# A gated cross-attention and routed-experts block: mask rows by DMA for one-row tiles, and another order of VectorE's small operations

## The chip, the cores and the metric

The kernel runs on one core of a Trainium2 chip. The metric is the device time of one execution in microseconds (us); smaller is better. A core has TensorE (PE), VectorE (DVE), ScalarE (ACT), GpSimd (POOL) and SyncE (SP), which run their own instruction streams and meet at semaphores, and DMA queues that SP, ACT and POOL feed. "PEld" in the rows is TensorE's loading of weights, which overlaps its matmuls.

## The reference

64 batches of 128 tokens with 128 channels; each batch has a context of 77 rows with 96 channels.

```python
x = x + tanh(g_xattn[0]) * xattn(layernorm(x), ctx, mask, Wq, Wk, Wv, Wo)
x = x + tanh(g_ffn[0]) * ffn(layernorm(x), Wg, W11, W12, W2)

# xattn: 16 heads of 8 channels
scores = einsum('bhid,bhjd->bhij', q, k) * 8 ** -0.5
scores = where(mask[:, None, None, :], scores, -finfo.max)
out = (softmax(scores) @ v) @ Wo
# ffn: 8 experts of 128 -> 256 -> 128, the two with the highest gate are used
gate_scores = softmax(x @ Wg); topk_scores, topk_idx = top_k(gate_scores, 2)
fused = gate * sigmoid(gate) * value        # gate = x @ W11[e], value = x @ W12[e]
out = sum_k topk_scores[k] * (fused @ W2)[topk_idx[k]]
```

The mask is one row of 77 flags for each batch, the same for all heads and all tokens.

## The kernel before

The work has three stages. The first goes over the 64 batches: layer norm, cross-attention, the second layer norm, the gate, and a scatter of every token's row to its two experts in DRAM (`expert_in`), by indirect DMAs of GpSimd. The second goes over 135 tiles of 128 rows of single experts, and the third adds the results to `x`. The change lies in the first stage.

**The first stage is a software pipeline written by hand.** `run(engine, attend, step)` calls an engine's `step(s)` for steps -4 to 71; steps 12 to 55 are a hardware loop of four steps a turn (UNROLL is 4). In a step every engine does one piece for each of several batches: `s.has(k)` asks if batch (step + k) exists, and `need(engine, s, semaphore)` waits for what another engine did. `par` and `slot` pick one of two and one of four buffers. So the order within an engine is that of the code, and the engines are held together by these waits alone.

**TensorE** in a step (lines 777 to 876): the scores of batch s (first the mask, L788, then twelve matmuls, L793: four groups of four heads, each in its own 32 rows of the array, in three parts that make up the precision), values, keys and queries of batch s+2 (L802 to L805), transposes of the probabilities of batch s-1 (L816, L824) and of the normed output `onorm` of batch s-2 (L827), transposes of two layer norms (L836, L839), probabilities times values of batch s-1 (L850, L855), the output projection of batch s-2 (L867), the gate and the counts for the routing (L869, L874). Before L816 it waits for `onorm_done` of VectorE.

The mask is an accumulated term of the scores: `mask_b` holds, on all 128 partitions, -3.4e38 for a masked column and 0 else, and `first_b` is a weight matrix whose first row is one and the rest zero. So each L788 is a matmul with 128 rows, of which one counts:

```python
pe.matmul(ps_s[:, g, 0:SW], first_b[:, :], bias.to_broadcast([P, HPG, M]), start=True, stop=False)
```

There are four in a step, one for each group, 308 columns each.

**VectorE** in a step: adds the attention's output to `x` (L912, waits for L874 of the step before by `wo_done`), copies the gate's sums (L920), then small operations (`dest`, the rows to scatter to, L930; `bn_stats` L933 and L941; the best eight gates L936; the reciprocal L946), then `onorm` (L959), statistics (L963, L965), the indices of the best gates (L970), the negative mean and the variance (L975, L976), `pick` (L983), then the maxima of the scores (L990), the subtraction (L998), and the splitting of keys and queries (L1010, L1013, and L329 by `spread_keys`).

**GpSimd** in a step: L329 (by `spread_keys`, the low part of the keys) and L632 (values spread over heads), then, behind a wait for L976, L639 and L642 (the layer norms' scales), L648 to L661 (counts and rows of the routing), and two indirect DMAs (L665), which wait for `dest`. The DMAs come from step 8 on.

**SyncE** issues the loads of weights and of `x` at the start, in one queue: `wk`, `wv`, `wq`, `x` in five pieces, `wo`, `wg`, then two loads of 1 MB (L526, L527) and eight of 128 KB (L529) of the experts' weights, which the second stage needs, and then seven stores of a padding row (L533). After that it waits for the table of tiles.

## Time and profile before

| | |
|---|---|
| median of 3 runs | 731.53 us (729.45 to 731.6) |
| the profiled execution | 729.68 us, span 727.9 us |
| TensorE busy | 628.5 us (86% of the span) |
| TensorE weight loads busy | 584.8 us (80%) |
| VectorE busy | 577.1 us (79%) |
| ScalarE busy | 427.2 us (59%) |
| GpSimd busy | 505.8 us (69%) |
| first mask matmul of step 0, of step 63 | at 18.3 us, at 422.0 us |

The profiled execution is 1.85 us below the median of the runs, and 1.78 us longer than its own span. Times within the trace count from the span's start. The first stage reaches to about 470 us; busy shares are averages over the three stages.

### The profile page before, as it was taken

How to read it: one execution, taken by the hardware profiler on the slowest of the kernel's cores; microseconds unless marked ns; L12 is line 12 of the kernel's file. 1: busy time of each engine (PE TensorE's matmuls, PEld its weight loads, DVE VectorE, ACT ScalarE, POOL GpSimd, SP SyncE). 2: the span in 40 equal slices, each digit the busy share in tenths (PEclk: the TensorE clock that was granted, in tenths of full speed). 3: DMA queues.
4: the chain of work that ended last, by engine and by line, in shares of the span. 5: the costliest groups of instructions: out<-in, count | busy, mean ns of one | idle time of the engine just before them, and what ended most of it. 6: DMA issues, size and time to landing. Idle time of an engine off the chain costs nothing. (4 is left out here: it accounts for less than half of the span.)

```text
span 727.9 us, 21559 instructions
## 1 busy us (share of the span) xinstructions
PE 628.5 (86%) x5915; PEld 584.8 (80%) x5916; DVE 577.1 (79%) x1889; ACT 427.2 (59%) x1052; POOL 505.8 (69%) x973
## 2 busy tenths in 40 slices
PE   3999999999999999999999982099999999999300
PEld 2799999999999999999999882099999999998300
DVE  4688999999999999999999953557787778666377
ACT  5467777777777777777777652134444444444064
POOL 5533777877777777777787766538888888878500
PEclk9999999999999999999999985589999999999755
DMA  8900111111111111111111000223333333322099
GB/s 228 293 18 18 36 38 35 37 39 39 35 35 36 35 39 39 39 35 35 33 39 35 24 19 28 63 68 90 91 87 87 87 88 89 88 81 84 28 353 339
DMA packets 60552, 54.76 MB, mean 75 GB/s; under 512 B 9262, under 2 KB 51059, under 8 KB 60513
## 3 DMA queue, kind: packets, MB, share of 16 engines
q1 hardware_dynamic: 44224, 30.18, 14.5%
q0 software_dynamic: 8416, 17.06, 7.0%
q10 hardware_dynamic: 7872, 7.06, 3.4%
q8 instruction: 18, 0.29, 0.2%
q14 instruction: 22, 0.17, 0.1%
HBM read 32.01 MB, written 22.71 MB: 75 GB/s over the span
## 5 line engine op out<-in xcount | busy, mean ns | idle before, releaser
L665 POOL DMA_INDIRECT expert_in<-pay,dest x128 | 130.2, 1018 | 53.2 <-issue 52.4
L410 POOL DMA_INDIRECT expert_out<-ye,to x135 | 137.0, 1015 | 31.1 <-POOL to L406 18.2
L447 PE MATMUL ps_s<-xeT,w1e 128*128 128x128 f32 x1080 | 145.8, 279 | 1.4 <-issue 1.1
L447 PEld LDWEIGHTS ps_s<-xeT,w1e 128*128 128x128 f32 x1080 | 132.9, 194 | 3.9 <-issue 3.2
L850 PE MATMUL ps_ao<-vbd,probT 128*128 128x54 f32 x1024 | 124.2, 276 | 0.0
L850 PEld LDWEIGHTS ps_ao<-vbd,probT 128*128 128x128 f32 x1024 | 121.3, 195 | 1.2
L426 ACT ACTIVATE sg<-ps_s 128x256 f32<-128x256 f32 x135 | 51.7, 383 | 90.3 <-PE ps_s L447 90.3
L491 DVE TENSOR_TENSOR ff<-sg,ps_s 128x256 f32<-128x256 f32 x135 | 56.9, 421 | 54.8 <-ACT sg L426 40.8
L998 DVE TENSOR_TENSOR prob<-ps_s,smax 128x1024 f32<-128x1024 f32 (+1 forms) x128 | 96.4, 794 | 2.2
L721 ACT ACTIVATE vkq<-ps_t 128x461 f32<-128x461 f32 x64 | 35.6, 557 | 103.1 <-PE ps_t L805 98.1
L990 DVE TENSOR_REDUCE smax<-ps_s 128x16 f32<-128x1232 f32 x64 | 91.5, 1430 | 2.3 <-PE ps_s L793 2.3
L715 ACT ACTIVATE prob<-prob 128x1232 f32<-128x1232 f32 x64 | 77.9, 1217 | 0.1
L505 DVE TENSOR_SCALAR w1e<-w_s 128x512 f32 x135 | 72.8, 540 | 4.9 <-PE ps_s L447 3.4
L639 POOL TENSOR_TENSOR rstd<-vare,neg_half 128x2 f32<-128x2 f32 x71 | 50.6, 713 | 29.5 <-DVE vare L976 29.2
L329 POOL TENSOR_TENSOR kbd<-kq_low,khead 128x308 fp32r<-128x308 f32 x64 | 46.5, 727 | 24.5 <-DVE kq_low L1013 23.2
L788 PE MATMUL ps_s<-mask_b,first_b 128*128 (+1 forms) x256 | 45.8, 301 | 1.6 <-ACT q_high L737 1.6
L406 POOL TENSOR_TENSOR to<-xe,no_row 128x1 uint32<-128x1 uint32 x135 | 33.1, 245 | 16.7 <-DVE ye L498 14.1
L458 PE MATMUL ps_ao<-w_s,ff 128*128 x272 | 42.3, 278 | 0.5 <-DVE ye L498 0.5
L724 ACT ACTIVATE probT<-ps_ao 128x512 f32<-128x512 f32 x64 | 37.9, 593 | 6.2 <-PE ps_ao L816 6.2
L816 PE MATMUL ps_ao<-ident,prob 128*128 128x128 f32 x256 | 39.0, 276 | 2.7 <-DVE onorm L959 2.7
L458 PE MATMUL ps_bw<-w_s,ff 128*128 x268 | 40.9, 276 | 0.0
L855 PE MATMUL ps_ao<-vbd,probT 104*128 104x72 f32 x256 | 40.5, 282 | 0.0
(152 smaller groups left out, 1586.5 us busy)
## 6 DMA issues: line engine op xcount, KB each, us to landing
xe<-expert_in SPq DMA_DIRECT2D x135, 66.0 KB
yk<-expert_out SPq DMA_DIRECT2D x32, 256.0 KB, 6.0
ctxT<-in_ctx ACTq DMA_DIRECT2D x64, 96.0 KB
out<-x_all SPq DMA_DIRECT2D x16, 256.0 KB, 5.9
expert_out<-ye,to POOLq DMA_INDIRECT x135
w_s<-in_L_ffn_W SPq DMA_DIRECT2D x2, 1024.0 KB, 11.0
expert_in<-pay,dest POOLq DMA_INDIRECT x128, 2.4
w_s<-in_L_ffn_W SPq DMA_DIRECT2D x8, 128.0 KB, 6.0
```

The source lines that it names most:

```text
L410: pool.indirect_dma_start(out=expert_out[:, :], out_offset=bass.IndirectOffsetOnAxis(ap=to[:, s.slot(-3), :], axis=0), in_=ye[:, s.slot(-3 ...
L426: act.activation(sg[:, s.par(0), :], ps_h[:, s.slot(0), 0:I], ACT.Silu).then_inc(silu_done, 1)
L447: last = pe.matmul(ps_h[:, s.slot(0), c * P:(c + 1) * P], w1e[:, s.slot(0), c * P:(c + 1) * P], xeT[:, s.slot(0), :], start=True, stop=True)
L458: last = pe.matmul(ps_y[s.par(0)][:, 0:D], ff[:, s.slot(-2), c * P:(c + 1) * P], w2_s[:, bass.ds(e, 1), c, :].rearrange("p a n -> p (a n)" ...
L491: dve.tensor_tensor(out=ff[:, s.slot(0), :], in0=sg[:, s.par(0), :], in1=ps_h[:, s.slot(0), I:2 * I], op=ALU.mult).then_inc(f_done, 1)
L505: dve.tensor_scalar(out=w1e[:, s.slot(2), :], in0=w1_s[:, bass.ds(e, 1), :].rearrange("p a n -> p (a n)"), scalar1=1.0, scalar2=None, op0= ...
L639: pool.tensor_tensor(out=rstd[:, k, :], in0=vare[:, k, :], in1=neg_half[:, :], op=ALU.pow).then_inc(rstd_done, 1)
L665: pool.indirect_dma_start(out=expert_in[:, :], out_offset=bass.IndirectOffsetOnAxis(ap=dest[:, s.par(-8), c:c + 1], axis=0), in_=pay[:, s. ...
L715: act.activation(prob[:, s.par(-1), :], prob[:, s.par(-1), :], ACT.Exp).then_inc(exp_done, 1)
L850: pe.matmul(ps_o[:, :, 2 * c * VW:2 * (c + 1) * VW], probT[:, c * P:(c + 1) * P], vb[:, 0, 2 * c:2 * c + 2, :].rearrange("p h d -> p (h d) ...
L990: dve.tensor_reduce(out=smax[:, s.par(0), :].rearrange("p (g h) -> p g h", g=GROUPS), in_=sc, axis=AX_X, op=ALU.max).then_inc(max_done, 1)
L998: last = dve.tensor_tensor(out=part, in0=sc[:, :, :, lo:hi], in1=top.to_broadcast([P, GROUPS, HPG, hi - lo]), op=ALU.subtract)
```

## The change

The mask no longer goes through 128-row matmuls. `mask_b` stays as it is, but for every batch a DMA of SyncE copies the batch's 77 values from partitions 0, 32, 64 and 96 of `mask_b` to the same partitions of a small buffer `mrow` with four slots. TensorE's mask matmuls then read one row each, at the first row of each group's 32 rows, with a row of ones as weights. The copies are issued four steps ahead, each behind the scores of the batch that used the slot before, and stand in SyncE's stream behind the loads and ahead of the padding stores. On VectorE the reciprocal and one `bn_stats` move ahead of `dest`, and `onorm` names more waits. `dest` has four buffers instead of two, and so its wait for a scatter goes two steps further back. GpSimd loses two fills of `first_b` (its count of `const_pool` shrinks by two).

```diff
--- before.py
+++ after.py
@@ -114,7 +114,7 @@
         mask_u8 = sb("mask_u8", [P, NB * M], U8)
         mask_b = sb("mask_b", [P, NB, M], BF16)
         ones_b = sb("ones_b", [P, P], BF16)
-        first_b = sb("first_b", [P, P], BF16)
+        mrow = sb("mrow", [P, UNROLL, M], BF16)
         band = sb("band", [P, HEADS])
         khead = sb("khead", [P, HPG])
         vhead = sb("vhead", [P, 2, HEADS])
...
@@ -528,6 +529,15 @@
                 for e in range(E):
                     sp.dma_start(w2_s[:, e, :, :], w2[e, :, :].rearrange("(c i) h -> i c h", c=IC)).then_inc(s_wffn, 16)
 
+
+                def step(s):
+                    if s.has(4):
+                        need(sp, s, sc_done)
+                        src = mask_b[0:P:GR, bass.ds(s.n(4), 1), :] if s.looped else mask_b[0:P:GR, s.n(4):s.n(5), :]
+                        sp.dma_start(mrow[0:P:GR, s.slot(4), :], src.rearrange("p a m -> p (a m)")).then_inc(s_mrow[s.slot(4)], 16)
+                sp.wait_ge(mask_done, 1)
+                run(sp, attend, step)
+
                 sp.wait_ge(s_pad, 1)
                 for k in range(TILES_PAD):
                     sp.dma_start(expert_in[E * SLOTS + k * P:E * SLOTS + (k + 1) * P, :], padrow[:, :]).then_inc(s_tail, 16)
...
@@ -769,7 +777,6 @@
                         pe.wait_ge(s_w, 3 * 16)
                         pe.wait_ge(wk_scaled, 1)
                     if s.at(0):
-                        pe.wait_ge(mask_done, 1)
                         pe.wait_ge(const_pool, VALUES)
                         pe.wait_ge(s_wo, 2 * 16)
                     if s.at(6):
...
@@ -782,10 +789,12 @@
                         need(pe, s, kl_done, -1)
                         need(pe, s, qh_done, -1)
                         need(pe, s, sub_done, -1)
-                        bias = mask_b[:, bass.ds(s.n(0), 1), :] if s.looped else mask_b[:, s.n(0):s.n(1), :]
+                        pe.wait_ge(s_mrow[s.slot(0)], (s.turn(0) + 1) * 16)
 
                         for g in range(GROUPS):
-                            pe.matmul(ps_s[:, g, 0:SW], first_b[:, :], bias.to_broadcast([P, HPG, M]), start=True, stop=False)
+                            r = g * GR
+                            pe.matmul(ps_s[:, g, 0:SW], ones_b[r:r + 1, :],
+                                      mrow[r:r + 1, s.slot(0), :].unsqueeze(1).to_broadcast([1, HPG, M]), start=True, stop=False)
 
                         for q_part, k_part in ((0, 0), (0, 1), (1, 0)):
                             for g in range(GROUPS):
...
@@ -920,42 +929,40 @@
                     dve.tensor_copy(out=lrt[:, s.par(0), :, :].rearrange("p a e -> p (a e)"), in_=ps_bw[:, D:D + 3 * E]).then_inc(wo_taken, 1)
 
                     need(dve, s, m8_kept, -2)
+                    if s.has(-2):
+
+                        need(dve, s, pv_done, -1)
+                        o = ps_ao[:, 0:HEADS * VW].rearrange("p (h d) -> p h d", d=VW)
+                        dve.reciprocal(out=rden[:, s.par(0), :], in_=o[:, :, HD]).then_inc(rden_done, 1)
+                    if s.has(4):
+
+                        if not s.looped and s.n(4) in XC[1:3]:
+                            dve.wait_ge(s_x[XC.index(s.n(4))], 16)
+                        dve.bn_stats(out=bnst[:, s.par(0), 0, :], in_=rows(x_all, s, 4)).then_inc(bn1_done, 1)
                     need(dve, s, wo_taken)
                     if s.has(-8):
 
                         need(dve, s, prow_done, -1)
-                        if s.looped or s.has(-10):
-                            dve.wait_ge(scat[s.slot(-10)], (s.turn(-10) + 1) * (TOPK * 16))
+                        if s.looped or s.has(-12):
+                            dve.wait_ge(scat[s.slot(-12)], (s.turn(-12) + 1) * (TOPK * 16))
                         with nc.allow_low_precision(reason="one term is not zero, a whole number below 2 ** 24"):
-                            dve.tensor_reduce(out=dest[:, s.par(-8), :], in_=prow[:, s.par(-8), :, :], axis=AX_X,
+                            dve.tensor_reduce(out=dest[:, s.slot(-8), :], in_=prow[:, s.par(-8), :, :], axis=AX_X,
                                               op=ALU.add).then_inc(dest_done, 1)
                     if s.has(-3):
                         dve.bn_stats(out=bnst[:, s.par(0), 1, :], in_=rows(x_all, s, -3)).then_inc(bn2_done, 1)
                     if s.has(-6):
 
                         dve.max(out=m8[:, s.par(-6), :], in_=lrt[:, s.par(0), 0, :]).then_inc(max8_done, 1)
+                    if s.has(-2):
+                        need(dve, s, rden_done)
                     if s.has(4):
-
-                        if not s.looped and s.n(4) in XC[1:3]:
-                            dve.wait_ge(s_x[XC.index(s.n(4))], 16)
-                        dve.bn_stats(out=bnst[:, s.par(0), 0, :], in_=rows(x_all, s, 4)).then_inc(bn1_done, 1)
-                    if s.has(-2):
-
-                        need(dve, s, pv_done, -1)
-                        o = ps_ao[:, 0:HEADS * VW].rearrange("p (h d) -> p h d", d=VW)
-                        dve.reciprocal(out=rden[:, s.par(0), :], in_=o[:, :, HD]).then_inc(rden_done, 1)
+                        need(dve, s, bn1_done)
+                    if s.has(-3):
+                        need(dve, s, bn2_done)
                     if s.has(-6):
                         need(dve, s, pick_done, -2)
-                    if not s.has(-2):
-                        if s.has(4):
-                            need(dve, s, bn1_done)
-                        if s.has(-3):
-                            need(dve, s, bn2_done)
-                        if s.has(-6):
-                            need(dve, s, max8_done)
+                        need(dve, s, max8_done)
                     if s.has(-2):
-
-                        need(dve, s, rden_done)
                         dve.tensor_tensor(out=onorm[:, s.par(-2), :, :], in0=o[:, :, 0:HD],
                                           in1=rden[:, s.par(0), :].unsqueeze(2).to_broadcast([P, HEADS, HD]),
                                           op=ALU.mult).then_inc(onorm_done, 1)
```

SyncE's stream around the edit, before; names are buffers, `w_s` the experts' weights:

```order
L527 DMA w_s<-in_L_ffn_W 128x8x256
L529 DMA w_s<-in_L_ffn_W 128x2x128 x8
L533 DMA expert_in<-padrow 128x132 [waits s_pad]
L533 DMA expert_in<-padrow 128x132 x6
L536 TENSOR_LOAD eint [waits s_tab]
```

And of the change, where lines are numbered anew; the last rows shown are one of the four copies of the hardware loop and the end:

```order
L528 DMA w_s<-in_L_ffn_W 128x8x256
L530 DMA w_s<-in_L_ffn_W 128x2x128 x8
L537 DMA mrow<-mask_b 4x77 [waits mask_done]
L537 DMA mrow<-mask_b 4x77 x3
L537 DMA mrow<-mask_b 4x77 [waits sc_done] x12
L537 ISA [waits sc_done]
L537 DMA mrow<-mask_b 4x77
L537 DMA mrow<-mask_b 4x77 [waits sc_done] x4
L543 DMA expert_in<-padrow 128x132 [waits s_pad]
```

The 64 copies stand between the experts' weights and the padding stores; the first four, of batches 0 to 3, wait for the mask alone.

VectorE's stream in one step of the hardware loop, before:

```order
L912 SCALAR_TENSOR_TENSOR x_all<-ps_bw,gains,x_all 128x128 [waits wo_done]
L920 COPY lrt<-ps_bw 128x24 [waits next_done,wo_done]
L930 TENSOR_REDUCE dest<-prow 128x2 [waits prow_done,scat2,wo_taken,m8_kept]
L933 BN_STATS bnst<-x_all 128x6
L936 MAX m<-lrt 128x8
L941 BN_STATS bnst<-x_all 128x6
L946 RECIPROCAL rden<-ps_ao 128x16 [waits pv_done]
L959 TENSOR_TENSOR onorm<-ps_ao,rden 128x128 [waits rden_done,pick_done]
L963 BN_AGGR mv<-bnst 128x2
```

And of the change, the same step:

```order
L921 SCALAR_TENSOR_TENSOR x_all<-ps_bw,gains,x_all 128x128 [waits wo_done]
L929 COPY lrt<-ps_bw 128x24 [waits next_done,wo_done]
L936 RECIPROCAL rden<-ps_ao 128x16 [waits pv_done,m8_kept]
L941 BN_STATS bnst<-x_all 128x6
L949 TENSOR_REDUCE dest<-prow 128x2 [waits scat0,prow_done,wo_taken]
L952 BN_STATS bnst<-x_all 128x6
L955 MAX m<-lrt 128x8
L966 TENSOR_TENSOR onorm<-ps_ao,rden 128x128 [waits pick_done,bn2_done,max8_done,bn1_done,rden_done]
L970 BN_AGGR mv<-bnst 128x2
```

The same eight operations stand ahead of the aggregates, `onorm` still last among them; the waits for the copy (`wo_taken`) and for the reciprocal (`rden_done`) now have two and four operations between them and what they wait for, and the last operation ahead of `onorm` is the maximum, for which it waits.

## Rows read from the trace of the kernel before

**Rows 1.** Busy times by stretch: us, PE, PEld, DVE, ACT, POOL, granted clock, DMA.

```profile
214.00:240.00 26.00, 26.00 (x266) 23.85 (x265) 24.21 (x88) 19.54 (x45) 20.29 (x41) 1.00 0.13 36
```

**Rows 2.** Timeline of PEld, one step: start us, us, engine, line, operation, tiles.

```profile
217.88 0.39 PEld L788 LDWEIGHTS ps_s<-mask_b,first_b 128*128 128x128 bf16 x4
218.52 0.30 PEld L793 LDWEIGHTS ps_s<-kbd,q_high 32*128 32x128 f32 x8 [0.26 <-issue]
218.78 0.19 PEld L793 LDWEIGHTS ps_s<-kbd,kq_low 32*128 32x128 f32 x4
...
220.03 0.47 PEld L816 LDWEIGHTS ps_ao<-ident,prob 128*128 128x128 f32 x4
...
224.19 0.12 PEld L874 LDWEIGHTS ps_bw<-pick,ones_b 128*128 128x128 bf16 x2
224.24 0.39 PEld L788 LDWEIGHTS ps_s<-mask_b,first_b 128*128 128x128 bf16 x4
```

**Rows 3.** Timeline of DVE, a step earlier, the same columns.

```profile
205.45 0.35 DVE L912 SCALAR_TENSOR_TENSOR x_all<-ps_bw,gains,x_all 128x128 f32 x1 [0.20 <-PE ps_bw L874]
205.72 0.17 DVE L920 COPY lrt<-ps_bw 128x24 f32<-128x24 f32 x1
205.93 0.17 DVE L930 TENSOR_REDUCE dest<-prow 128x2 uint32<-128x16 f32 x1
...
206.47 0.24 DVE L946 RECIPROCAL rden<-ps_ao 128x16 f32<-128x16 f32 x1
206.82 0.29 DVE L959 TENSOR_TENSOR onorm<-ps_ao,rden 128x128 f32<-128x128 f32 x1
...
207.30 0.34 DVE L975 TENSOR_SCALAR neg_mean<-mv 128x2 f32<-128x2 f32 x1
207.56 0.15 DVE L976 TENSOR_SCALAR vare<-mv 128x2 f32<-128x2 f32 x1
...
211.81 0.35 DVE L912 SCALAR_TENSOR_TENSOR x_all<-ps_bw,gains,x_all 128x128 f32 x1 [0.16 <-PE ps_bw L874]
```

**Rows 4.** Timeline of POOL in the same step and the next.

```profile
206.96 0.64 POOL L632 TENSOR_TENSOR vbd<-vkq,vhead 128x256 f32<-128x256 f32 x1
207.79 0.72 POOL L639 TENSOR_TENSOR rstd<-vare,neg_half 128x2 f32<-128x2 f32 x1 [0.18 <-DVE vare L976]
...
213.37 0.62 POOL L632 TENSOR_TENSOR vbd<-vkq,vhead 128x256 f32<-128x256 f32 x1
```

**Rows 5.** Timeline of DVE, then POOL, in step 60, behind the hardware loop.

```profile
405.20 0.17 DVE L975 TENSOR_SCALAR neg_mean<-mv 128x2 f32<-128x2 f32 x1
405.28 0.60 DVE L976 TENSOR_SCALAR vare<-mv 128x2 f32<-128x2 f32 x1
...
405.20 0.64 POOL L632 TENSOR_TENSOR vbd<-vkq,vhead 128x256 f32<-128x256 f32 x1
405.95 0.72 POOL L639 TENSOR_TENSOR rstd<-vare,neg_half 128x2 f32<-128x2 f32 x1
```

**Rows 6.** Timeline of PEld: steps 0 and 63.

```profile
18.34 0.65 PEld L788 LDWEIGHTS ps_s<-mask_b,first_b 128*128 128x128 bf16 x4 [1.03 <-issue]
19.48 0.50 PEld L793 LDWEIGHTS ps_s<-kbd,q_high 32*128 32x128 f32 x8 [0.50 <-issue]
...
422.03 0.39 PEld L788 LDWEIGHTS ps_s<-mask_b,first_b 128*128 128x128 bf16 x4
```

**Rows 7.** Timeline of ACT: when the mask is ready in SBUF.

```profile
8.19 4.40 ACT L693 ACTIVATE mask_b<-mask_u,unmasked 128x4928 bf16<-128x4928 uint8 x1 [0.83 <-DMA mask_u<-in_mask_BxS_bf]
```

**Rows 8.** SP's queue behind the weights: issue of L533, and from issue to landing.

```profile
30.50 4.86 SPq L533 DMA_DIRECT2D expert_in<-padrow  x7
...
DMA to landing us min/median/max: 3.1/3.9/4.0
```

**Rows 9.** DMA issues of the whole run: count, size, median us to landing.

```profile
expert_in<-padrow SPq DMA_DIRECT2D x15, 66.0 KB, 1.9
```

**Rows 10.** Waits from 418 to 470 us: in total, times, longest.

```profile
DVE dest L930 <- DMA expert_in<-pay,dest: 11.1, 4, 3.5
```

More of the change, by code:

```diff
@@ L151, in flamingo_block @@
         prow = sb("prow", [P, 2, TOPK, E])
-        dest = sb("dest", [P, 2, TOPK], U32)
+        dest = sb("dest", [P, UNROLL, TOPK], U32)
         ustri = sb("ustri", [P, P], BF16)
@@ L159, in flamingo_block @@
         s_mask = sem("s_mask")
+        s_mrow = [sem(f"s_mrow{i}") for i in range(UNROLL)]
         s_ctx = [sem(f"s_ctx{i}") for i in range(UNROLL)]
@@ L323, in flamingo_block @@
         XN = len(XC) - 1
-        EARLY, VALUES, ROUTING = 5, 6, 10
+        EARLY, VALUES, ROUTING = 5, 4, 8
         def spread_keys(eng, s, lag, part):
@@ L563, in constants_of_values @@
                     pool.memset(ones_b[:, :], 1.0)
-                    pool.memset(first_b[:, :], 0.0).then_inc(const_pool, 1)
-                    pool.wait_ge(const_pool, 3)
-                    pool.memset(first_b[0:1, :], 1.0).then_inc(const_pool, 1)
+                    pool.wait_ge(const_pool, 2)
                     v = vhead[:, 0, :].rearrange("p (a b) -> p a b", b=2)
@@ L576, in constants_of_values @@
                                        base=0, pattern=[[0, NC_B], [-KB, HPC]], channel_multiplier=1).then_inc(const_pool, 1)
-                    pool.wait_ge(const_pool, 5)
+                    pool.wait_ge(const_pool, 3)
                     pool.affine_select(out=w, in_=w, compare_op=ALU.is_ge, fill=0.0,
@@ L665, in step @@
                             pool.indirect_dma_start(out=expert_in[:, :],
-                                                    out_offset=bass.IndirectOffsetOnAxis(ap=dest[:, s.par(-8), c:c + 1], axis=0),
+                                                    out_offset=bass.IndirectOffsetOnAxis(ap=dest[:, s.slot(-8), c:c + 1], axis=0),
                                                     in_=pay[:, s.slot(-8), c, :], in_offset=None).then_inc(scat[s.slot(-8)], 16)
```

## The prediction

> **What bounds the kernel now.** I read the busy times by stretch first. In the first stage TensorE never stops (26.00 us busy of 26.00), and VectorE is close behind with 24.21 us [rows 1]. So I read the timelines of one step, for what each engine waits for. In its step TensorE goes from one mask matmul's weights to the next in 6.36 us, and the only gap in the rows shown is the 0.26 us behind the mask [rows 2]. VectorE waits 0.16 to 0.20 us a step, for TensorE's last matmul of the step before (L912) [rows 3]. GpSimd waits 0.18 us a step, for VectorE's variance (L976) [rows 4]. Three loops of nearly one length run beside each other, and a change to one of them is worth only what the next one leaves.
>
> *TensorE by itself*: 6.36 us.
>
> *VectorE and TensorE*: from L912 to the end of `onorm` (205.45 to 206.82 + 0.29) 1.66 us [rows 3]; from L816, which waits for `onorm`, to the end of the step's last weights 4.28 us (220.03 to 224.19 + 0.12) [rows 2]; and two hand-overs. As L816 doesn't stand idle, these have at most 6.36 - 5.94 = 0.42 us; I take 0.3, so 6.24.
>
> *GpSimd and VectorE*: from L639 (207.79) to the end of the next L632 (213.37 + 0.62) 6.20 us, in which GpSimd waits for nobody; then 0.19 us from the end of L632 (206.96 + 0.64 = 207.60) to L639 (207.79) [rows 4]. Together 6.39. The 0.19 looks like a wait for a late VectorE, but VectorE is held there by GpSimd: L975 took 0.34 us and ended at 207.64, just behind L632's end [rows 3, 4]. In step 60 it is L976 that is held, for 0.60 us where it took 0.15 before, and it ends at 405.88, behind L632's end at 405.84; there L639 follows after 0.11 us [rows 3, 5]. So this loop passes through GpSimd's own instruction, and a faster VectorE doesn't shorten it unless L975 and L976 come ahead of L632.
>
> The Trainium skill ("SBUF — State Buffer", section "Who interferes with whom") says that VectorE and GpSimd share a pair of ports, that the one that issues first has it for its whole instruction and that the other "fully blocks". The rows of L975, L976 and L632 agree, with 0.60 us for 0.15. A reader who takes GpSimd's 0.18 us for a plain wait would let the step shrink with VectorE, which is the second rival below.
>
> **The change, part by part.**
>
> *The copies of the mask, at the start.* Step 0 needs the first `mrow`. The mask is ready in SBUF at 8.19 + 4.40 = 12.59 us [rows 7], and step 0's scores start at 18.34 [rows 6]. But the copies stand in SyncE's stream behind all loads of weights, and SyncE comes to the instruction that stands there now at 30.50 us [rows 8]. The first copy can't be issued before. The seven stores that go into the queue at this place land 3.1 to 4.0 us after their issue, median 3.9, where all 15 of the run have a median of 1.9 [rows 8, 9]: the queue is still full of weights. I take 3.9, so the copy lands at 34.4 and step 0's scores start 34.4 - 18.3 = 16.1 us later. Behind that matmul TensorE's whole stream waits, and so does everything else: ScalarE for L805, VectorE at L990 for the scores. Nothing of the later steps gets done meanwhile, so the delay is not won back. The bounds are 30.50 + 1.9 = 32.4 (14.1 us later) if the queue doesn't matter, and 35.4 (17 us) if the issue itself is held up for another microsecond.
>
> The Trainium skill ("DMA: Bandwidth & Descriptors", sections "Queues, rings and completion order" and "Why a DMA increments its semaphore by 16 and not by 1") says that descriptors are consumed in ring order on each of the 16 DMA engines, and also that a DMA of four partitions uses only four of them. By the first the copy waits for the weights, as the stores' 3.9 us bear out; by the second it waits for a quarter of the rings alone and may land a little sooner, somewhere between my value and the lower bound.
>
> The other 60 copies are issued four steps, some 25 us, ahead. Even 4 us to land hide in that. SyncE has nothing else to do; the seven stores of the padding go out behind step 59 instead and are needed after the stage's end. No cost.
>
> *The mask matmuls.* From the mask's weights to those of L793 are 0.64 us in a step (217.88 to 218.52) [rows 2]. The matmuls of L793, in four groups of 32 rows, take 0.26 us for eight, so 0.13 for four side by side [rows 2]. If one-row matmuls in the same four groups run alike, the mask takes 0.13, and the gap of 0.26 ahead of L793 moves ahead of the mask. Part of it will be hidden behind the small L874: the saving lies between 0.64 - 0.13 - 0.26 = 0.25 and 0.64 - 0.13 = 0.51 us; I take 0.37. TensorE's own loop falls to 6.0 us. In steps 0 and 1 TensorE runs at half its speed (weights of the mask in 0.65 us against 0.39) [rows 2, 6] and the mask takes 1.14 us (18.34 to 19.48) [rows 6]; there four side by side take 0.26 and the saving is 0.88 us each, all of it on the path, since VectorE waits for the scores: 1.7 us.
>
> *VectorE's order.* An operation that waits for the result of the one before it starts behind its end: L930 starts 0.04 us after L920's, L959 0.11 us after L946's. One without such a wait can start 0.08 us ahead of it (L976 before the end of L975) [rows 3]. So each wait costs 0.12 to 0.19 us. The change fills two of them with other work and makes one, for the maximum, so it gains one: 0.16 us. Should the five semaphores that `onorm` now names cost something each, it is 0.05; if both waits vanish and the new one costs nothing, 0.3. The loop of VectorE and TensorE falls from 6.24 to about 6.1 us.
>
> *What the third loop leaves of it.* GpSimd's work is unchanged. Where L975 stands now, 0.34 us behind the start of L632 (207.30 and 206.96), it comes earlier by 0.16 us of order and by the 0.16 us of waiting at L912: to within 0.02 us of L632's start [rows 3, 4]. That is where step 60 has it (both at 405.20 as near as the rows tell): L975 passes, L976 is held, and L639 follows L632 by 0.11 instead of 0.19 us [rows 5]. So I take 0.08 us a step. The bounds are 0 (L975 still comes too late) and 0.2 (both pass, and L639 follows L632 directly, with the loop at GpSimd's own 6.20 or a little less). GpSimd has its DMAs from step 8 on; ahead of that its loop is shorter and the other two bound the step, where I take 0.25 us.
>
> *`dest` in four buffers.* At the stage's end VectorE waits for scatters at L930, four times, 11.1 us in all [rows 10]. The change removes these waits. But the scatters are GpSimd's, and at the end GpSimd's own chain of DMAs sets the pace, so I count nothing; if that cover weren't there it would be at most some of the 3.5 us of the longest.
>
> **The sum**, against the profiled execution's 729.68 us: + 16.1 (first copy) - 1.7 (steps 0 and 1) - 1.8 (steps 2 to 8, 7 x 0.25) - 4.4 (steps 9 to 63, 55 x 0.08) = 737.9. The median of the runs is 1.85 us above that execution, so 739.7. As a check on size: from step 0 to step 63 the stage takes 403.69 us, 6.41 a step [rows 6]; the change must win 0.2 us a step or more throughout only to pay for its start.
>
> **The rivals.**
>
> *No gain in the steps* (0.25): VectorE comes a little later than I think, L975 is held as now, 6.39 stays from step 9 on. The sum without the 4.4: 744.1 us. For it: my margin is 0.02 us. Against: step 60.
>
> *GpSimd's loop opens* (0.2): L975 and L976 slip in ahead of L632. Then 55 x 0.2 = 11.0 instead of 4.4: 733.1 us. For it: the other two loops would allow 6.1. Against: to come ahead of L632 VectorE must win another 0.1 to 0.2 us, and L329 of GpSimd runs just before.
>
> *Faster than before* (0.05): the step must shrink by more than (16.1 - 1.7 - 1.8 + 2.2) / 55 = 0.27 us from step 9 on, or by 0.23 if the copy lands at the lower bound. This is the opened loop again, with GpSimd's L632 and L639 overlapping so that its loop is 6.15: 0.24 x 55 = 13.2, and with a delay of 14.1, 728.9 us. It takes more than GpSimd's rows show.
>
> *The change doesn't do what it says* (0.05): matmuls of one row don't run beside each other, the mask costs TensorE what it did. Then only the delay is left, 729.68 + 16.1 + 1.85 = 747.6 us. Against: L793 does run so, in the same groups of rows.
>
> **How the numbers follow.** My forecast has 0.45, with its own range of 737 to 742. A measurement of this kernel can tell 0.3% from no change, 2.2 us. Below 729.3 lie the faster case and a little of the opened loop, 0.07; from 729.3 to 733.7 half of the opened loop and an edge of the forecast, 0.12; above 0.81. The range goes from the opened loop with an early copy, 732, to the case without gain with a later copy, 746.
>
> **What would show it.** In the changed kernel's profile: step 0's mask matmul near 34.4 us, released by a DMA; four mask matmuls to L793's weights in about 0.13 us (0.26 in steps 0 and 1); `onorm`'s end 1.50 us behind the start of the first operation of the step; a step of about 6.3 us from step 9 on, with GpSimd's L639 still close behind its L632 and a long variance or mean on VectorE; TensorE with gaps for the first time. I am wrong if the copy lands well before 32 us, or if the step comes near 6.15 us.

## The result, and the profile after

The changed kernel takes 735.84 us (median of 6 runs, 734.09 to 736.85) and the kernel before, on the same chip, 731.39 us: a ratio of 1.0076, 95% interval 1.006 to 1.0091. It is slower by 0.8%, more than the 0.3% that can be told. The profiled execution took 735.44 us with a span of 733.7, so 5.76 us more than the 729.68 of before.

*The start.* The timeline of PEld in the changed kernel, at the mask's and the scores' weights of steps 0, 1, 2, 9 and 63:

```profile
34.39 0.14 PEld L796 LDWEIGHTS ps_s<-mrow,ones_b 1*128 1x128 bf16 x4 [17.27 <-issue]
34.43 0.57 PEld L802 LDWEIGHTS ps_s<-kbd,q_high 32*128 32x128 f32 x8
...
39.71 0.14 PEld L796 LDWEIGHTS ps_s<-mrow,ones_b 1*128 1x128 bf16 x4 [1.25 <-DVE kq_low L1020]
...
48.02 0.10 PEld L796 LDWEIGHTS ps_s<-mrow,ones_b 1*128 1x128 bf16 x4
...
88.56 0.10 PEld L796 LDWEIGHTS ps_s<-mrow,ones_b 1*128 1x128 bf16 x4
...
428.47 0.10 PEld L796 LDWEIGHTS ps_s<-mrow,ones_b 1*128 1x128 bf16 x4
```

The waits of TensorE (PE) and VectorE (DVE) for it from 10 to 45 us (in total, times, longest):

```profile
PE ps_s L796 <- DMA mrow<-mask_b: 17.0, 1, 17.0
DVE smax L997 <- PE ps_s L802: 16.5, 1, 16.5
```

And SyncE's queue (start, us, number):

```profile
30.41 18.91 SPq L537 DMA_DIRECT2D mrow<-mask_b  x7
```

SyncE issues the first copy at 30.41, TensorE starts 3.98 us later, and it had waited 17 us for this copy. (The profile has no landing time for these copies, so TensorE's start stands for it here and below.) Step 0 starts 16.05 us later than in [rows 6]. The same marks of the kernel before are 18.34 (step 0), 24.60, 33.28, 77.11 (step 9) and 422.03 (step 63), so the 5.8 us are made up like this:

| part | before, us | after, us | difference |
|---|---|---|---|
| step 0 starts | 18.34 | 34.39 | +16.05 |
| steps 0 and 1 | 14.94 | 13.63 | -1.31 |
| steps 2 to 8 | 43.83 | 40.54 | -3.29 |
| steps 9 to 62 (54 spacings) | 344.92 (6.387 each) | 339.91 (6.295) | -5.01 |
| step 63 to the end of the span | 305.9 | 305.2 | -0.64 |

*A steady step*, for TensorE (PEld, one step of the changed kernel; compare [rows 2]):

```profile
201.90 0.10 PEld L796 LDWEIGHTS ps_s<-mrow,ones_b 1*128 1x128 bf16 x4
201.91 0.34 PEld L802 LDWEIGHTS ps_s<-kbd,q_high 32*128 32x128 f32 x8
202.19 0.19 PEld L802 LDWEIGHTS ps_s<-kbd,kq_low 32*128 32x128 f32 x4
202.57 0.30 PEld L811 LDWEIGHTS ps_t<-wv_s,ctxT 96*128 96x128 f32 x2 [0.18 <-issue]
...
203.92 0.42 PEld L825 LDWEIGHTS ps_ao<-ident,prob 128*128 128x128 f32 x4 [0.39 <-issue]
```

The four one-row mask tiles start 0.01 us ahead of the scores, where four 128-row ones took 0.64, and the gap of 0.26 between them [rows 2] is gone; 0.10 of it has moved ahead of the mask, whose weights now start 0.15 us behind those of the operation before (201.75 and 201.90) instead of 0.05 (224.19 and 224.24 in [rows 2]). A new one stands at L825, 0.39 us: the transposes now wait for `onorm`. The stretch of [rows 1], and the waits from 100 to 380 us (in total, times, longest), say the same:

```profile
214.00:240.00 26.00, 24.95 (x278) 23.44 (x280) 24.98 (x88) 20.32 (x46) 20.81 (x41) 1.00 0.12 36
```

```profile
PE ps_ao L825 <- DVE onorm L966: 11.2, 43, 0.5
...
DVE onorm L966 <- DVE m L955: 4.8, 22, 0.2
POOL rstd L647 <- DVE vare L983: 2.2, 12, 0.2
```

TensorE is busy 24.95 of 26 us where it was 26.00. It no longer sets the step by itself, and VectorE has more busy time than before (24.98 against 24.21) for the same work. The timeline of VectorE (DVE), from the step's first operation on (compare [rows 3]), shows what the time is:

```profile
202.30 0.34 DVE L921 SCALAR_TENSOR_TENSOR x_all<-ps_bw,gains,x_all 128x128 f32 x1
...
203.23 0.15 DVE L955 MAX8 m<-lrt 128x8 f32<-128x8 f32 x1
203.52 0.29 DVE L966 TENSOR_TENSOR onorm<-ps_ao,rden 128x128 f32<-128x128 f32 x1
...
204.00 0.17 DVE L982 TENSOR_SCALAR neg_mean<-mv 128x2 f32<-128x2 f32 x1
204.07 0.63 DVE L983 TENSOR_SCALAR vare<-mv 128x2 f32<-128x2 f32 x1
...
209.99 0.29 DVE L966 TENSOR_TENSOR onorm<-ps_ao,rden 128x128 f32<-128x128 f32 x1 [0.22 <-DVE m L955]
...
210.47 0.55 DVE L982 TENSOR_SCALAR neg_mean<-mv 128x2 f32<-128x2 f32 x1
210.94 0.15 DVE L983 TENSOR_SCALAR vare<-mv 128x2 f32<-128x2 f32 x1
```

And GpSimd's (POOL) in the same two steps (compare [rows 4]):

```profile
204.03 0.63 POOL L640 TENSOR_TENSOR vbd<-vkq,vhead 128x256 f32<-128x256 f32 x1
204.78 0.72 POOL L647 TENSOR_TENSOR rstd<-vare,neg_half 128x2 f32<-128x2 f32 x1
...
210.36 0.62 POOL L640 TENSOR_TENSOR vbd<-vkq,vhead 128x256 f32<-128x256 f32 x1
211.17 0.72 POOL L647 TENSOR_TENSOR rstd<-vare,neg_half 128x2 f32<-128x2 f32 x1 [0.18 <-DVE vare L983]
```

In the first step `neg_mean` (204.00) gets in 0.03 us ahead of GpSimd's L640 (204.03), only `vare` is held until L640 is over, and L647 follows L640's end by 0.12 us. In the second `neg_mean` comes 0.11 us too late, is held itself, and `vare` follows behind it; there L647 comes 0.19 us behind. Of the 45 steps from 100 to 384 us `vare` is held (over 0.25 us) in 21, `neg_mean` in 12, and neither in 12. For most of the stage this repeats with the four steps of a turn of the hardware loop: `vare`, `neg_mean`, `vare`, neither. Before the change it was `neg_mean` in 28 of 44 steps and never `vare`, but in all 44 L647's counterpart came 0.18 us or more behind, also where nothing was held.

At the stage's end a wait only changed its name (from 415 to 480 us; compare [rows 10]):

```profile
DVE dest L949 <- POOL prow L658: 12.3, 5, 2.9
```

### The profile page after: what moved, and what is told of

The parts are those of the page before. It is cut to its first block and busy times, and to the rows that moved or that the text cites. A ratio compares the mean times of both kernels' runs of the same rounds, so it can differ in the third digit from the quotient of the medians.

```text
span 733.7 us, 21833 instructions
## 1 busy us (share of the span) xinstructions
PE 603.6 (82%) x5915; PEld 572.2 (78%) x5916; DVE 580.2 (79%) x1889; ACT 434.4 (59%) x1052; POOL 506.4 (69%) x971
## 5 line engine op out<-in xcount | busy, mean ns | idle before, releaser
L859 PE MATMUL ps_ao<-vbd,probT 128*128 128x54 f32 x1024 | 122.2, 273 | 0.0
L647 POOL TENSOR_TENSOR rstd<-vare,neg_half 128x2 f32<-128x2 f32 x71 | 50.8, 715 | 19.1 <-DVE vare L983 16.3
L825 PE MATMUL ps_ao<-ident,prob 128*128 128x128 f32 x256 | 41.3, 285 | 16.6 <-DVE onorm L966 16.4
L825 PEld LDWEIGHTS ps_ao<-ident,prob 128*128 128x128 f32 x256 | 27.6, 143 | 26.2 <-issue 18.8
L640 POOL TENSOR_TENSOR vbd<-vkq,vhead 128x256 f32<-128x256 f32 x64 | 40.5, 633 | 0.0
```

What stands on the lines that cost most here:

```text
L825: last = pe.transpose(dst[:, (c % 4) * P:(c % 4 + 1) * P], pr[:, c * P:(c + 1) * P], ident[:, :])
L859: pe.matmul(ps_o[:, :, 2 * c * VW:2 * (c + 1) * VW], probT[:, c * P:(c + 1) * P], vb[:, 0, 2 * c:2 * c + 2, :].rearrange("p h d -> p (h d) ...
```

## The experiments

Twelve kernels. "Idle ahead of rstd" is GpSimd's idle time in front of its `rstd` operation from 100 to 380 us (43 to 46 steps). It is what is left of the loop that runs through GpSimd, since GpSimd's own part, from the start of `rstd` to the end of the next `vbd`, takes 6.20 to 6.22 us on average in each of these kernels (6.37 in the one with added work). In three of them the last step, 62, is longer than 7 us, and the column "a step" holds it: 9.88 us in "more GpSimd" (the granted clock was 0.57 from 412.8 to 422.6 us, and 1.00 in the 6 us ahead of it), 7.75 in "first copies ahead of the weights" (0.79 from 411 to 419) and 7.46 in "sums, copies in pauses" (0.77 from 400.5 to 408).

| kernel | median us | ratio to before, 95% | step 0 at | a step, 9 to 63 | idle ahead of rstd, us |
|---|---|---|---|---|---|
| before | 730 to 731 | 1 | 18.34 | 6.387 | 8.2 |
| changed | 735.84 | 1.0076 (1.006 to 1.0091) | 34.39 | 6.295 | 4.5 |
| first copies by ScalarE | 722.12 | 0.9874 (0.9844 to 0.9904) | 21.41 | 6.296 | 4.4 |
| first copies ahead of the weights | 728.91 | 0.9959 (0.9935 to 0.9984) | 25.02 | 6.312 | 4.6 |
| mask alone | 741.69 | 1.0166 (1.0128 to 1.0205) | 34.22 | 6.379 | 8.1 |
| order and four `dest` buffers | 729.61 | 0.9982 (0.9967 to 0.9997) | 18.00 | 6.386 | 7.9 |
| more GpSimd | 729.50 | 0.999 (0.9974 to 1.0006) | 20.88 | 6.446 | 1.8 |
| sums, nothing held | 714.46 | 0.9781 (0.9754 to 0.9809) | 21.07 | 6.155 | 0.0 |
| fewer waits | 717.81 | 0.9823 (0.9793 to 0.9852) | 21.61 | 6.215 | 1.3 |
| sums and fewer waits | 715.40 | 0.9787 (0.9759 to 0.9815) | 21.45 | 6.158 | 0.0 |
| sums, copies in pauses | 716.23 | 0.9801 (0.9773 to 0.9829) | 20.83 | 6.186 | 0.0 |
| `dest` in two buffers | 734.80 | 1.0048 (1.0031 to 1.0065) | 34.67 | 6.284 | 4.5 |
| before, sums | 731.45 | 1.0005 (0.9987 to 1.0022) | 18.61 | 6.388 | 8.2 |
| mask alone, sums | 734.74 | 1.0051 (1.0032 to 1.007) | 34.51 | 6.240 | 2.4 |

**The first copies, by ScalarE.** The four kernels of the middle of the table (more GpSimd, sums, fewer waits, sums and fewer waits) start from this one.

```
+                        act.wait_ge(mask_done, 1)
+                        for b in range(UNROLL):
+                            act.dma_start(mrow[0:P:GR, b, :], mask_b[0:P:GR, b:b + 1, :]...).then_inc(s_mrow[b], 16)
```

> The changed kernel, with the first four copies of the mask issued by ScalarE right behind its operation that makes the mask, instead of by SyncE behind the loads of weights. My theory: the late first copy costs 16 us and nothing else of the change costs anything at the start. The copy is issued at about 12.7 us and lands by 17, ahead of step 0's other inputs, so step 0 starts at 18.3 us as before the change, and the profiled execution comes to 735.4 - 16 = 719.4 us: faster than the kernel before by 1.4% (ratio 0.986). Rival: the delay is cover for something else that is late too (the context's loads, VectorE's constants), and step 0 starts at 20 us or more and the first steps are slower for it; then only part comes back, 722 us or more. A second rival: the four issues hold ScalarE up in front of its work on the first x, and step 0 starts 2 to 3 us later than in the kernel before.

The span fell by 13.1 us, from 733.7 to 720.6, with step 0 12.98 us earlier, and the steps stayed what they were. So the first copy's place is worth 13 us, and with it elsewhere the change makes the kernel 1.3% faster. The second rival holds for the rest. ScalarE's queue and its next operation, from 12 us on:

```profile
12.62 2.77 ACTq L705 DMA_DIRECT2D mrow<-mask_b  x4
15.44 0.49 ACT L722 ACTIVATE xn<-x_all,shift,rstd 128x128 f32<-128x128 f32 x1 [2.85 <-issue]
```

Four issues take 2.77 us, `xn` starts at 15.44 instead of 12.49, and step 0 starts 3.07 us after that of the kernel before.

**Ahead of the weights, by SyncE.**

```
+                sp.wait_ge(mask_done, 1)
+                for b in range(UNROLL):
+                    sp.dma_start(mrow[0:P:GR, b, :], ...).then_inc(s_mrow[b], 16)
                 sp.dma_start(w1_s[:, :, 0:I], ...
```

> The changed kernel, with the first four copies left in SyncE's queue but placed ahead of the loads of the experts' weights and behind those of x. If the delay is the issue's place in SyncE's stream (issue at 30.4 us), the copies are now issued at about 16 us and, with 4 us to land, step 0 starts at about 20 us, 14 us earlier than in the changed kernel: 721 us. If it is the queue's content that counts, the copy waits for the loads of x that are ahead of it and lands at 24 to 28 us, and the time is 725 to 729 us.

SyncE came to it at 16.45 us, and TensorE's wait for the copy ended at 25.02, 8.6 us later; the first issue alone took 4.4 us (SyncE's queue, span and number of the four):

```profile
16.45 6.13 SPq L529 DMA_DIRECT2D mrow<-mask_b  x4
```

So both count, the place in the stream and what is in the queue. It is the second case of the expectation, with 728.91 us at the upper end of its 725 to 729.

**In ScalarE's pauses**, two copies behind each of two `xn`, together with the sums of below.

> The kernel with the sums in place of the operations with a scalar (713.0 us span, 6.155 us a step), with the first four copies of the mask issued by ScalarE in its pauses: two behind its second xn (it waits there for TensorE from 14.9 to 16.5 us) and two behind its third (from 18.6 to 22.7 us), instead of all four in a row behind the mask. Theory: the four issues at 0.69 us each were what made step 0 start at 21.1 to 21.6 us instead of 18.3, so step 0 is back at 18.3 to 18.5 us and the time falls by 2.7 us, to 711 to 712.5 us. Rival: the copies, issued at 15 us instead of 12.6, now land behind 18.3 us, as SyncE's loads of x are in the queues: step 0 at 19 to 21 us and 712.5 to 714.5 us.

The pauses hid the issues, and the rival took most of what that won: step 0 starts at 20.83 us, inside its 19 to 21. The time, 716.23 us, is above both ranges (714.69 in the profiled execution, with the long step 62 of the table). ScalarE's queue, and TensorE's loads for step 0:

```profile
14.47 1.66 ACTq L724 DMA_DIRECT2D mrow<-mask_b  x2
```

```profile
20.83 0.14 PEld L800 LDWEIGHTS ps_s<-mrow,ones_b 1*128 1x128 bf16 x4 [3.50 <-POOL ustri L594]
```

TensorE starts 6.3 us behind the issue at 14.5, though ScalarE's own queue holds little else: a 96 KB load of the context, issued at 14.00. (The row names a constant of GpSimd's; the waits of PE have 3.2 us for the DMA.) The Trainium skill ("DMA: Bandwidth & Descriptors", section "Issuing engines are not separate DMA queues") says that transfers run on the same 16 engines and interleave whichever engine starts them. The trace agrees: of the 2.01 MB that moved from 14 to 21 us, 0.10 went through ScalarE's queue and 1.91 through SyncE's, and it was 3.98 us at 30.4 us, behind the last of the weights. How much of the 6.3 us the 96 KB ahead in the same queue cost isn't separated.

**The two halves of the change apart.** First the changed kernel with VectorE's old order: the reciprocal and the one `bn_stats` stand behind the maximum again, and ahead of `onorm` only `pick_done` and `rden_done` are named, as before. The four buffers of `dest` stay.

> The changed kernel with VectorE's small operations in the order of the kernel before; the copies, the one-row matmuls and the four buffers of dest stay. My theory, in which GpSimd's loop through the operations that it holds up sets the step: TensorE is freed but the step stays at 6.39 us less what VectorE's earlier start gives (at most the 0.16 us that it waited for TensorE), so 6.33 to 6.39 us a step, and 736 to 740 us in all. Rival, in which TensorE alone set the step and the order is worth nothing: the step is that of the changed kernel, 6.30 us, and the time 735.8. Rival, in which the order does harm (five waits): the step is below 6.30 and the time below 735.

The steps came as expected (6.379 us), the time didn't: 741.69 us, above the 736 to 740. From step 63 to the end of the span this kernel takes 307.15 us, 1.9 more than the changed one, for which the edit gives no reason.

Then the kernel before with the new order, and with `dest` in four buffers, which a later run shows to be worth nothing:

> The kernel before, with VectorE's new order and dest in four buffers, and the mask by the 128-row matmuls as before. My theory: TensorE's own loop of 6.36 us stays, and GpSimd's of 6.39 gives up at most 0.03 us of it to an earlier mean and variance; so 6.36 to 6.39 a step and 728.5 to 731.5 us, no change that can be told (ratio 0.997 to 1.0). Rival, in which the order alone brings what the changed kernel gains a step (0.09 us): 6.30 us a step and 726 us, ratio 0.992. Rival, in which the waits ahead of onorm cost VectorE 0.2 us in half of the steps: ratio 1.005 or more.

Each half by itself brings nothing: 6.379 and 6.386 us a step against 6.387; together they bring 0.092. That is what loops of equal length look like. With the mask alone TensorE has time over, and VectorE is still held at every step; the groups of `neg_mean` on VectorE and of `rstd` on GpSimd in that kernel, 100 to 380 us (count, then busy time, mean ns, idle time before them):

```profile
L647 POOL TENSOR_TENSOR rstd<-vare,neg_half 128x2 f32<-128x2 f32 x44 | 31.6, 718 | 8.1 <-DVE vare L985 8.1
...
L984 DVE TENSOR_SCALAR neg_mean<-mv 128x2 f32<-128x2 f32 x44 | 26.0, 592 | 0.0
```

**Nothing to hold.** The two tiny operations become sums over one and two elements:

```
-  dve.tensor_scalar(out=neg_mean[:, k, :], in0=mv[:, k, :, 0], scalar1=-1.0, ..., op0=ALU.mult)
-  dve.tensor_scalar(out=vare[:, k, :], in0=mv[:, k, :, 1], scalar1=LN_EPS, ..., op0=ALU.add)
+  dve.tensor_reduce(out=neg_mean[:, k, :], in_=mv[:, k, :, 0:1], axis=AX_X, op=ALU.add, negate=True)
+  dve.tensor_reduce(out=vare[:, k, :], in_=mv[:, k, :, 1:3], axis=AX_X, op=ALU.add)   # mv[..., 2] = LN_EPS
```

> The same kernel with neg_mean and vare each made by a sum over one and over two elements (with the small constant as a third column of mv) instead of an operation with a scalar; the numbers are the same. If these operations with a scalar are what GpSimd's L640 holds up, through the port that both want, the long 0.55 to 0.63 us at L982 or L983 become 0.15 and VectorE wins 0.4 us a step; L647 of GpSimd then follows L640 by its own pace. My theory: GpSimd's loop falls from 6.30 to its own 6.2, so 0.05 to 0.1 us a step, 716 to 719 us. Rival one: the gap between L640 and L647 is GpSimd's own and only VectorE gets its 0.4 us, which it then spends waiting: no change, 722 us. Rival two: VectorE's held time counted in full for the loop of VectorE and TensorE, and the step falls to 6.1 us or less: 712 us or less.

VectorE and GpSimd in this kernel, the same pair of operations side by side:

```profile
205.96 0.15 DVE L986 TENSOR_REDUCE neg_mean<-mv 128x2 f32<-128x2 f32 x1
206.03 0.15 DVE L987 TENSOR_REDUCE vare<-mv 128x2 f32<-128x4 f32 x1
206.09 0.38 DVE L993 TENSOR_TENSOR pick<-iota_e,ix 128x16 bf16<-128x16 f32 x1
```

```profile
205.76 0.64 POOL L640 TENSOR_TENSOR vbd<-vkq,vhead 128x256 f32<-128x256 f32 x1
206.35 0.72 POOL L647 TENSOR_TENSOR rstd<-vare,neg_half 128x2 f32<-128x2 f32 x1
```

Both sums run in 0.15 us in the middle of L640, L647 starts without a gap, and the step falls by 0.14 us to 6.155: more than I expected (0.05 to 0.1), as the gap between L640 and L647, 0.09 us on average, goes altogether and L647 now starts just ahead of L640's end (206.35 against 206.40). The hold moves to `pick`, 0.38 us where it took 0.16, and there it delays nothing of GpSimd's. The Trainium skill ("SBUF — State Buffer", section "Who interferes with whom") says that on this chip a reduction never contends with GpSimd, that an operation with a scalar can, and that one with two inputs in SBUF does against GpSimd's reads. All three rows agree.

**More work on GpSimd**: one unused sum of two elements a step.

> The kernel with the first four copies issued by ScalarE (722.1 us median, 720.6 us span, 6.296 us a step from step 9 on), with one more small operation on GpSimd in each step: a sum of turn_add with itself into a tile that nobody reads, ahead of the token's sum. GpSimd's small operations take 0.20 us and follow each other at 0.15 to 0.34 us. My theory: GpSimd's loop sets the step, so the step grows by all of it, 0.15 to 0.3 us, to 6.45 to 6.6, and the time by 8 to 17 us, to 730 to 739 us. Rival, in which the loop of VectorE and TensorE sets the step and GpSimd only comes along: less than 0.05 us a step, 722 to 725 us.

GpSimd's own part grew by 0.15 us, to 6.37, and the spacing of `rstd` from 6.31 to 6.39 on average from 100 to 384 us. So the loop does set the step, but half of the added work was absorbed, and my theory of all of it missed (729.50 us, for 730 to 739): the later L640 let `neg_mean` pass more often (the idle time ahead of `rstd` fell from 4.4 to 1.8 us). The rest of the 0.15 us a step in the table is step 62, 9.88 us long at the lower clock.

**Fewer waits ahead of `onorm`.** The edit leaves two of the five, the maximum's and `pick_done` of two steps before; the expectation counts it as one.

```
-                    if s.has(-2):
-                        need(dve, s, rden_done)
-                    if s.has(4):
-                        need(dve, s, bn1_done)
-                    if s.has(-3):
-                        need(dve, s, bn2_done)
                     if s.has(-6):
                         need(dve, s, pick_done, -2)
                         need(dve, s, max8_done)
...
```

> The same kernel with one semaphore named ahead of onorm, that of the last small operation (max), instead of five; VectorE runs in order, so the one covers the others. In the changed kernel onorm starts 0.22 us behind the end of max in half of the steps. If the five instructions of waiting cost that, onorm comes 0.1 us earlier on average. My theory, in which GpSimd's loop sets the step: it changes less than 0.02 us a step, 721 to 723 us. Rival, in which VectorE and TensorE set it: 0.1 us a step less, 716 to 717 us.

I missed this one. `onorm` did end 0.11 us earlier (1.58 to 1.47 us behind the start of the step's first operation, on average), and the step fell by 0.08 us to 6.215, near the rival's 0.1. But the way to it was another: VectorE now comes ahead of L640 more often, `neg_mean` or `vare` is held in 14 of 46 steps instead of 33 of 45, and the idle time ahead of `rstd` falls from 4.4 to 1.3 us. Here 0.11 us of VectorE's earliness, through the hold, was worth 0.08.

**Both.**

> Both together: the sums in place of the operations with a scalar, and one semaphore ahead of onorm. My theory: the same as with the sums alone, 716 to 719 us, since GpSimd is the bound in both. Rival, in which the loops of VectorE and of GpSimd bound alternate steps: the two gains add or do more than add, 712 us or less.

No more than the sums alone, 6.158 us a step (715.40 us; both kernels are faster than the 716 to 719 expected). So with nothing held the fewer waits bring nothing, which fits that they worked through the hold. It doesn't prove it, as GpSimd's own part sets the step in both.

**The sums in the kernel before, and with the mask and four `dest` buffers alone.**

> The kernel before (128-row mask matmuls, its own order) with nothing changed but the sums in place of the operations with a scalar. GpSimd's loop falls to 6.17 us a step here too, so what is left is TensorE's own loop. Theory: TensorE alone sets the step at its 6.36 us, the step falls from 6.387 to 6.36 and the time by 1 to 2 us, to 728.5 to 730 us. Rival: TensorE's 6.36 contains waits for VectorE that the trace doesn't show as such; VectorE's 0.4 us shorten them, the step is 6.2 to 6.3 us, and the time 719 to 725 us.

> The changed kernel with VectorE's order of before (741.7 us median, 6.379 us a step) and the sums in place of the operations with a scalar. Theory: the order counted only because it brought the held operations ahead of GpSimd's L640; with nothing left to hold, the old order does as well as the new: 6.15 to 6.2 us a step, 728 to 731 us. Rival: the order is worth its own 0.1 us in the loop of VectorE and TensorE, which is the next bound: 6.25 to 6.3 us a step, 734 to 737 us.

The first gives the loop of TensorE by itself. Nothing is held any more, `neg_mean` and `vare` take 0.30 us a step together instead of 0.47, VectorE waits that away (14.5 us for TensorE's L874 in 44 steps), and TensorE is busy 26.00 us of 26.00:

```profile
214.00:240.00 26.00, 26.00 (x266) 23.84 (x266) 23.63 (x92) 19.18 (x45) 20.18 (x41) 1.00 0.12 36
```

The step stays at 6.388, so this theory missed: 6.36 us was the length of one step, and TensorE's own loop is on average as long as the step before the change. And GpSimd's idle time ahead of `rstd` stays at 8.2 us with nothing held. The second gives the loop of VectorE and TensorE with the old order: 6.240 us, and each waits for the other (waits from 100 to 380 us):

```profile
PE ps_ao L825 <- DVE onorm L969: 8.8, 44, 0.2
...
DVE x_all L922 <- PE ps_bw L883: 7.6, 39, 0.2
```

My theory there, that the order would count for nothing, fell: with the hold gone the order is worth 0.085 us (6.240 against 6.155, where GpSimd takes over as the bound).

**`dest` in two buffers again.**

> The changed kernel with dest in two buffers again, and the wait for the scatters of ten steps before instead of twelve. Theory: at the stage's end VectorE waits for GpSimd either way, so the time doesn't change by more than 1 us (735 to 737 us). Rival: the four buffers are what made the drain 0.64 us shorter, and the waits come back with up to 3.5 us of the longest: 737 to 740 us.

The theory holds: 6.284 us a step, and 305.5 us from step 63 to the end of the span against 305.2. The four buffers are worth nothing, and the 0.64 us of the drain stay unexplained. They are small beside what that stretch differs by among the fourteen kernels, 304.9 to 307.9 us, though the code of the second and third stages is the same in all. The granted clock is low in its first 48 us (0.59 from 422 to 470 us before the change, 0.61 from 428.5 to 476 in the changed kernel); what that has to do with the spread isn't tested.

## Why the prediction was right where it was, and where it wasn't

**The first copy.** Right in place, cause and size: 34.39 us, 3.98 us behind its issue (3.9 taken), +16.05 us (16.1). The first experiments show that nothing else of the change costs anything, and that the delay isn't won back later.

**The mask matmuls.** The step of it that was mis-sized. I had the four one-row matmuls take 0.13 us and half of the 0.26 us gap move ahead of them. They take next to nothing (0.01 us from their weights to the next), and of the gap 0.10 us moved, near the half. From the mask's weights to those of L811 it is 0.67 us now and was 1.27 (217.88 to 219.15), 0.60 less; with the 0.10 that came back ahead of the mask 0.50 are saved, and step 2 shrank by 0.51. I took 0.37 and had 0.51 as the upper bound. I had put the scores' own time, twice 0.13 us for eight with weights and columns of their own, on matmuls that hold one row.

**Steps 0 and 1**: -1.31 us, not -1.7. Step 0 gave 0.94 us (6.26 to 5.32; 0.88 taken), step 1 only 0.37 (8.68 to 8.31). Step 1 is uneven in itself: in the ten other kernels with one-row tiles it took 7.2 to 8.4 us, and step 0 always 5.3, so the two steps' term is uncertain by about half a microsecond either way.

**Steps 2 to 8**: -3.29 us, not -1.8. This is the largest error of the sum. I took 0.25 us a step for the two loops that bound it there; it was 0.51 in step 2 (6.12 to 5.61) and 0.47 on average. TensorE's loop sets most of it, and VectorE's the rest: with the mask and four `dest` buffers alone these steps take 41.26 us, so 2.57 of the 3.29 come without the new order, and with the fewer waits they take 40.31 instead of 40.54. In step 8, where 0.38 us is won, L825's weights start 0.12 us behind the end of `onorm` (84.32 and 84.20).

**VectorE's order.** `onorm` ends 1.58 us behind the first operation's start on average, where it was 1.71: 0.13 us, 0.16 taken. (The 1.50 of the forecast started from one step's 1.66.) The five waits do cost something, for which I had given a lower value: `onorm` starts 0.22 us behind the end of `m` in 22 of 45 steps and 0.13 in the others; with two waits it is 0.10 and 0.03.

**The third loop.** Right for the changed kernel: a loop through GpSimd's own L632 that VectorE's speed reaches only through the hold. 6.387 fell to 6.295 us, 0.092 (0.08 taken); -5.01 us for -4.4. The sums in place of the held operations show the cause. What the prediction made of step 60, `vare` held instead of `neg_mean`, came true in 21 of 45 steps; in 12 `neg_mean` is held as before, and 12 with nothing held make up for those. So 0.08 is partly luck: it was meant for every step, and is a mean of three cases. For the kernel before, the reading was too narrow. I had put its 0.19 us between L632 and L639 down to the hold, but with the sums, and so nothing held, the gap is 0.19 us on average still and the step 6.388. There the hold and TensorE's own loop, of the same length, each keep the gap open.

**The three lengths**, each by a kernel of its own: TensorE 6.388 us (6.36 in the prediction), VectorE and TensorE 6.240 (6.24), GpSimd and VectorE 6.379 (6.39).

**The drain and `dest`**: nothing, as taken; the 0.64 us are below what can be told.

**The sum**: +5.76 us in the profiled execution, +8.2 predicted. The 1.85 us that I put between that and the median were 0.4 in this kernel, so the forecast of 739.7 is 3.9 us too high, 2.4 from the terms and 1.5 from that. The 735.84 us lie inside the whole range of 732 to 746, but below the 737 to 742 that I gave my own case. The opened loop's 733.1 is closer to the median than that, by its total only: it takes `neg_mean` and `vare` ahead of L640 in every step, at 0.2 us each, and that was so in 12 of 45, with 0.092 us a step in all.

## What to carry to other kernels

When a profile shows one engine never idle, remove its work only after asking how long the loops through the other engines are: here three of 6.39, 6.38 and 6.24 us stood beside each other, and neither half of the change moved the step alone. A transfer that is new in a kernel's start belongs where its data is ready and its queue is empty; the same four copies cost 16 us, 7 us or 3 us by their place. And a wait for another engine that ends exactly when one's own instruction ends may be one's own doing: change the kind of the held operation before its place.

## What the runs showed of the chip

- An operation of two elements a partition, 0.15 us by itself, took up to 0.65 us on VectorE when GpSimd's 256-element operation ran beside it, and ended with it. The same arithmetic as a reduction took 0.15 us beside it.
- Four loads of one-row weights and their matmuls, in the four groups of 32 rows, delay what follows by 0.01 us in a steady step and by 0.04 us in steps 0 and 1, where the scores' weights take 0.57 us instead of 0.34.
- Issuing one copy of 0.6 KB takes ScalarE 0.5 to 0.7 us, once 1.1, and four in a row held its next operation up by 2.9 us. While bulk loads run, TensorE, which waits for the copy, starts 4.0 to 8.6 us behind the start of its issue; in the 8.6 the issue itself took 4.4.
- With five semaphores named ahead of it an instruction of VectorE started 0.13 or 0.22 us behind the end of the last one it waits for, with two of them 0.03 or 0.10; 0.11 us less on average.
- The fastest kernel here, with the first copies by ScalarE and the sums, is 2.2% faster than the kernel before (0.9781, 0.9754 to 0.9809); that with the fewer waits besides can't be told from it.
